# Moving 128 shared feed-forward channels into unused columns and rows of the experts' tail blocks

**Trace summary.** One profiled execution on the slowest core, in us unless ns is written; L12 is line 12 of the kernel. 1 busy time (PEld: TensorE's weight loads), 2 busy tenths in 40 slices (PEclk: granted clock), 3 DMA queues, 4 the chain that ended last, 5 costly groups with the idle time before them and its releaser, 6 DMA issues.

```text
span 974.5 us, 15054 instructions
## 1 busy us (share of the span) xinstructions
PE 929.7 (95%) x3748; PEld 676.5 (69%) x3748; DVE 738.6 (76%) x1018; ACT 591.8 (61%) x940; POOL 392.2 (40%) x323
## 2 busy tenths in 40 slices
PE   4898999899999999999999999999999999999996
PEld 3676666577777777777777777777777777777774
DVE  6799897577777777777777777777777777777775
ACT  3666666566656665666666665666666666666663
POOL 4666764433333333333333333333333333332221
PEclk9999999999999999999999999999999999999999
DMA  6200112422232224222322232223222322212223
GB/s 218 92 22 22 39 28 69 134 77 67 70 129 64 67 67 130 67 66 67 130 67 66 66 121 69 66 72 118 68 69 73 118 67 67 75 58 67 74 84 142
DMA packets 39791, 78.77 MB, mean 81 GB/s; under 512 B 4640, under 2 KB 6048, under 8 KB 39776
## 3 DMA queue, kind: packets, MB, share of 16 engines
q1 hardware_dynamic: 39200, 78.43, 27.1%
q10 hardware_dynamic: 576, 0.17, 0.1%
HBM read 70.06 MB, written 8.52 MB: 81 GB/s over the span
## 4 chain that ended last, share of the span: by engine, by line
PE 71%; DVE 9%; issue 7%; ACT 6%; POOL 4%; DMA 1%; DVEq 0%; SPq 0%; POOLq 0%; ACTq 0%
PE ps L356 71%; ACT arena_r L580 3%; POOL arena_r L1092 1%; DVE arena_r L958 1%; POOL arena_r L1097 1%; ACT arena_f L580 1%; ACT L642 1%; ACT arena_f L615 1%; DVE arena_f L831 1%; POOL arena_f L1042 1%; DVE arena_f L780 1%; DVE arena_r L1018 1%; DVE arena_f L1007 1%; DVE arena_f L1016 1%; DVE arena_f L985 1%
## 5 line engine op out<-in xcount | busy, mean ns | idle before, releaser
L580 ACT ACTIVATE arena_r<-arena_f 64x512 fp32r<-64x512 f32 (+4 forms) x490 | 310.3, 636 | 188.4 <-DVE arena_f L1007 97.2
L356 PE MATMUL ps<-h_split,arena_r 128*128 (+3 forms) x1056 | 277.4, 402 | 2.7 <-DVE h_split L824 2.4
L1131 POOL TENSOR_TENSOR arena_f<-arena_f 128x512 f32<-128x512 f32 x64 | 83.2, 1300 | 439.7 <-ACT arena_f L725 439.7
L356 PE MATMUL ps<-arena_r 128*128 128x512 f32 (+3 forms) x880 | 236.3, 403 | 9.8 <-DVE arena_r L807 5.0
L356 PEld LDWEIGHTS ps<-h_split,arena_r 128*128 128x128 f32 (+1 forms) x1056 | 192.2, 186 | 60.0 <-issue 13.7
L356 PEld LDWEIGHTS ps<-arena_r 128*128 128x128 f32 (+3 forms) x880 | 163.2, 188 | 63.8 <-issue 20.4
L356 PE MATMUL ps<-h_split,W_even 128*128 (+3 forms) x768 | 206.3, 404 | 0.3 <-DVE a_packed L875 0.3
L356 PE MATMUL ps<-arena_r,W_even 128*128 128x512 f32 (+5 forms) x640 | 172.0, 401 | 0.0
L356 PEld LDWEIGHTS ps<-h_split,W_even 128*128 128x128 f32 (+1 forms) x768 | 139.9, 186 | 44.6 <-issue 11.2
L356 PEld LDWEIGHTS ps<-arena_r,W_even 128*128 128x128 f32 (+5 forms) x640 | 118.9, 186 | 41.6 <-issue 12.6
L580 ACT ACTIVATE arena_f<-ps 64x512 f32<-64x512 f32 (+2 forms) x96 | 55.3, 576 | 126.3 <-PE ps L356 112.9
(11 more groups left out here) (97 smaller groups left out, 856.3 us busy)
## 6 DMA issues: line engine op xcount, KB each, us to landing
arena_f<-soft_scratch SPq DMA_DIRECT2D x128, 256.0 KB, 3.5
arena_r<-packed_scratch SPq DMA_DIRECT2D x192, 48.0 KB
arena_f<-soft_scratch SPq DMA_DIRECT2D x64, 128.0 KB
raw<-in_raw SPq DMA_DIRECT2D x8, 996.0 KB, 5.0
y<-in_xT SPq DMA_DIRECT2D x8, 512.0 KB, 4.0
out_T<-y SPq DMA_DIRECT2D x8, 512.0 KB, 3.5
packed_scratch<-arena_r SPq DMA_DIRECT2D x24, 128.0 KB
scales<-in_scale SPq DMA_DIRECT2D x8, 368.0 KB, 3.7
```

The lines of the kernel that those rows point to most:

```text
L356: mm = pe.matmul(out, lhsT, rhs, start=first and n == 0, stop=last and n == len(parts) - 1)
L580: return act.activation(out, in_, ACT.Copy)
L1131: pool.tensor_tensor(sC, sC, scl[cur.p], ALU.mult).then_inc(scC[cur.p], 1)
```

**Starting point.**

| | before |
|---|---|
| time, median of 3 runs | 978.48 us (975.23 to 979.11) |
| span of the profiled execution | 974.5 us |
| TensorE matmuls, busy | 929.7 us (95%) x3748 |
| VectorE, busy | 738.6 us (76%) |
| ScalarE, busy | 591.8 us (61%) |
| GpSimd, busy | 392.2 us (40%) |
| TensorE busy, 30 to 130 us (chunk stage) | 91.55 of 100 us |
| VectorE busy, 30 to 130 us | 88.34 of 100 us |
| TensorE busy, 430 to 530 us (unit stage) | 99.47 of 100 us |
| VectorE busy, 430 to 530 us | 75.93 of 100 us |

**Task.**

```python
def expert(muW, gW, gqa, gqb, gs, uW, uqa, uqb, us, dW, dqa, dqb, ds, w):
    xe = x + w @ muW.T
    gate = jax.nn.silu(_fused_linear(xe, gW, gqa, gqb, gs, w))     # 176 channels
    up = _fused_linear(xe, uW, uqa, uqb, us, w)
    return _fused_linear(gate * up, dW, dqa, dqb, ds, w)
outs = jax.vmap(expert, in_axes=(0,) * 13 + (1,))(mask_up_W, gate_W, ..., down_scale, soft)
y = jnp.einsum('fth,tf->th', outs, scalar).reshape(b, s, h)        # scalar: a router weight per expert
sh = jax.nn.silu(hidden_states @ sh_gate_W.T) * (hidden_states @ sh_up_W.T) @ sh_down_W.T   # 352 channels
return y + sh
```

**Change tried.** The shared network keeps 224 of its 352 channels as two blocks (96 and 128) in the chunk stage. Of the other 128, 16 go to each expert: their gate weights into columns 48 to 63 of the tail block, their up weights into columns 112 to 127, their down weights into rows 112 to 127 of the block that held 64 adapter rows and 48 tail rows. The tail block so uses all 128 columns and rows. The 16 channels take no router scale and no adapter; the scale now multiplies only the 48 tail rows, on VectorE, where it was a product over 128 partitions on GpSimd. Three small transfers per expert fetch the 16 channels' weights from `boot` into the gaps of `raw`, after the expert's own weights have landed there. The order of calls in the chunk stage changes as the diff shows.

```diff
+FOLD = KR - TAIL
 CW = KR + TAIL
+CF = 2 * KR
+KEPT = ISH - F * FOLD
-SB = [(0, ISH - 2 * P), (ISH - 2 * P, P), (ISH - P, P)]
+SB = [(0, KEPT - P), (KEPT - P, P), (KEPT, P)]
+NB = 2
-        TAILS = slice(KR, CW)
+        TAILS = slice(KR, CF)
+        OWN = slice(KR, KR + TAIL)
...
+            def load_fold(e):
+
+                e = real(e)
+                sp.wait_ge(split_in, e * 16 + 16)
+                up = boot[:, BSG:BSD].rearrange("p (k b g m) -> p k b g m", k=KH, b=NB + 1, g=2)
+                gaps = raw[:, 0:KH * XW].rearrange("p (k m) -> p k m", k=KH)[:, :, XC:XC + CF]
+                gaps = gaps.rearrange("p k (g m) -> p k g m", g=2)[:, :, :, TAIL:KR]
+                for k in range(KH):
+                    sp.dma_start(gaps[:, k], up[:, k, NB, :, bass.ds(e * FOLD, FOLD)]).then_inc(raw_in, 16)
+                sp.dma_start(raw[CW:CF, DN + H:DN + 2 * H],
+                             boot[bass.ds(e * FOLD, FOLD), BSD + NB * H:BOOT]).then_inc(raw_in, 16)
...
                 load_rest(e)
+                load_fold(e)
...
             def g_products(e, bank):
 
-                pe.wait_ge(raw_in, e * 48 + 48)
+                pe.wait_ge(raw_in, e * 80 + 80)
...
                 shared_up(c, 0)
                 if not first:
                     gather(c - 1)
-                    shared_down(c - 1, 2)
+                    shared_down(c - 1, 1)
...
                     h_products(c + 1)
-                shared_up(c, 2)
                 shared_down(c, 0)
-                if not first and not last:
-                    groups_to_rows(c - 1)
-                shared_down(c, 1)
-                if last:
+                if not first:
                     groups_to_rows(c - 1)
...
-                product(pad, [(ADt[0:CW, n.w, 1, :], tail2[0:CW, :]),
+                product(pad, [(ADt[:, n.w, 1, :], tail2[:, :]),
...
-                product(pC[0:CW, :], from_h(n, XC, CW), last=False)
+                product(pC, from_h(n, XC, CF), last=False)
...
-                r = slice(0, CW)
+                r = slice(0, CF)
...
             def phase1(c, first, last):
                 if not last:
                     h_high(c + 1)
-                shared_silu(c, 2)
                 if not first:
                     group_rows(c - 1)
-                shared_high(c, 2, first)
-                if not first:
                     group_rows_high(c - 1)
...
-                act.activation(sC[TAILS, :], pC[0:TAIL, :], ACT.Silu).then_inc(silC[n.p], 1)
+                act.activation(sC[TAILS, :], pC[0:KR, :], ACT.Silu).then_inc(silC[n.p], 1)
...
-                g_rows(high, e, Wt[wp][:, 1, QGA:QGA + P + CW], slice(XGA, XGA + P + CW), g3g_ok, bank)
+                g_rows(high, e, Wt[wp][:, 1, QGA:QGC + TAIL], slice(XGA, XC + TAIL), g3g_ok, bank)
+                g_rows(high, e, Wt[wp][:, 1, QGC + KR:QGC + KR + TAIL], slice(XC + KR, XC + KR + TAIL), g3c_ok, bank)
...
-                if not first:
-                    shared_mul(c - 1, 2)
...
                 with when(dve, t, (16,), more):
                     n = cur
+                    dve.wait_ge(scl_in[n.p], n.same * 16 + 16)
+                    dve.wait_ge(silC[n.p], n.now)
+                    dve.tensor_tensor(sC[OWN, :], sC[OWN, :], scl[n.p][OWN, :], ALU.mult).then_inc(scC[n.p], 1)
                     dve.wait_ge(scC[n.p], n.now)
...
-                shared_low(c, 2)
...
                 with when(pool, t, (16,), more):
-                    pool.wait_ge(scl_in[cur.p], cur.same * 16 + 16)
-                    pool.wait_ge(silC[cur.p], cur.now)
-                    pool.tensor_tensor(sC, sC, scl[cur.p], ALU.mult).then_inc(scC[cur.p], 1)
                     if prev is None:
                         group_rows_low(NCH - 1)
+                    pool.wait_ge(scl_in[cur.p], cur.same * 16 + 16)
                     pool.wait_ge(silA[cur.p], cur.now)
                     pool.tensor_tensor(sA, sA, scl[cur.p], ALU.mult).then_inc(scA[cur.p], 1)
```

More of the change, by code:

```diff
@@ L37 @@
 TAIL = I - P
+FOLD = KR - TAIL
 CW = KR + TAIL
+CF = 2 * KR
 ISH = 2 * I
-SB = [(0, ISH - 2 * P), (ISH - 2 * P, P), (ISH - P, P)]
+KEPT = ISH - F * FOLD
+SB = [(0, KEPT - P), (KEPT - P, P), (KEPT, P)]
+NB = 2
 ROUTER = slice(P - E // 2, P)
-assert SB[0][1] == ROUTER.start
-XA, XGA, XC, XUB, XW = 0, P, 2 * P, 2 * P + CW, 3 * P + CW
+assert SB[0][1] == ROUTER.start and F * FOLD == P
+XA, XGA, XC, XUB, XW = 0, P, 2 * P, 2 * P + CF, 3 * P + CF
 QB = KH * XW
-QGA, QGC, QUC, QUB = QB, QB + P, QB + P + CW, QB + P + 2 * CW
-QW = 2 * P + 2 * CW
+QGA, QGC, QUC, QUB = QB, QB + P, QB + P + CF, QB + P + 2 * CF
+QW = 2 * P + 2 * CF
 DN = QB + QW
@@ L60 @@
 SGW = 3 * 2 * P
+SGK = NB * 2 * P
 BW2, BSG, BSD = 0, KH * H, KH * H + KH * SGW
 BOOT = BSD + 3 * H
+RSG = KH * H
 CONSTS = P + 3
@@ L139, in build @@
         LEFT = 13 * CH - used - CH
-        (W2s, SGs, SDs, xcs, hSs, sfs) = carve(
-            RA, [2 * KH * H, 2 * KH * SGW, 2 * 3 * H, 2 * KH * CH, 3 * 2 * CH, 2 * CH])
+        (W2s, SGs, _, SDs, xcs, hSs, sfs) = carve(
+            RA, [2 * KH * H, 2 * KH * SGK, 2 * CH, 2 * NB * H, 2 * KH * CH, NB * 2 * CH, 2 * CH])
         W2s = W2s.rearrange("p (s k m) -> p s k m", s=2, k=KH)
         SGs = SGs.rearrange("p (s k m) -> p s k m", s=2, k=KH)
-        SDs = SDs.rearrange("p (s b m) -> p s b m", s=2, b=3)
+        SDs = SDs.rearrange("p (s b m) -> p s b m", s=2, b=NB)
         xcs = xcs.rearrange("p (s k t) -> p s k t", s=2, k=KH)
-        hSs = hSs.rearrange("p (b s t) -> p b s t", b=3, s=2)
+        hSs = hSs.rearrange("p (b s t) -> p b s t", b=NB, s=2)
         sfs = sfs.rearrange("p (s t) -> p s t", s=2)
@@ L158, in build @@
         invf, invn = ex[:, 0, :], ex[:, 1, :]
-        SDraw = FA[:, used:used + 3 * H]
+        SDraw = FA[:, used:used + NB * H]
         r2 = carve(RA, [CH] * 16 + [2 * SPLITW])
@@ L174, in build @@
         APK = slice(P - 32, P - 32 + 3 * K)
-        TAILS = slice(KR, CW)
+        TAILS = slice(KR, CF)
+        SGraw = raw[:, RSG:RSG + KH * SGK]
+        OWN = slice(KR, KR + TAIL)
         def sem(name):
@@ L185, in pairs @@
             return [[sem(n + "_even"), sem(n + "_odd")] for n in names.split()]
-        (q_in, consts_in, x_in, w2_in, sg_in, sd_in, raw_in, soft_out, y_out) = sems(
-            "q_in consts_in x_in w2_in sg_in sd_in raw_in soft_out y_out")
+        (q_in, consts_in, x_in, w2_in, sg_in, sd_in, split_in, raw_in, soft_out, y_out) = sems(
+            "q_in consts_in x_in w2_in sg_in sd_in split_in raw_in soft_out y_out")
         (inv_f, inv_n, inv_w, inv_c, onehot_ok, q_mm, q_ok) = sems("inv_f inv_n inv_w inv_c onehot_ok q_mm q_ok")
@@ L207, in build @@
         scA, scC, wexp_in, wdn_in, scl_in, pk_in, pka_in = pairs("scA scC wexp_in wdn_in scl_in pk_in pka_in")
-        (foldQ, foldR, piece_hi, piece_lo, adw_hi, adw_lo, g_mm, g_hi, a3_ok, g3g_ok, g3u_ok, zeros_ok) = sems(
-            "foldQ foldR piece_hi piece_lo adw_hi adw_lo g_mm g_hi a3_ok g3g_ok g3u_ok zeros_ok")
+        (foldQ, foldR, piece_hi, piece_lo, adw_hi, adw_lo, g_mm, g_hi, a3_ok, g3g_ok, g3c_ok, g3u_ok, zeros_ok) = sems(
+            "foldQ foldR piece_hi piece_lo adw_hi adw_lo g_mm g_hi a3_ok g3g_ok g3c_ok g3u_ok zeros_ok")
         def f32(v):
@@ L239, in _ @@
             sp.dma_start(raw[:, BW2:BSG], boot[:, BW2:BSG]).then_inc(w2_in, 16)
-            sp.dma_start(raw[:, BSG:BSD], boot[:, BSG:BSD]).then_inc(sg_in, 16)
-            sp.dma_start(SDraw, boot[:, BSD:BOOT]).then_inc(sd_in, 16)
+            sp.dma_start(SGraw.rearrange("p (k m) -> p k m", k=KH),
+                         boot[:, BSG:BSD].rearrange("p (k m) -> p k m", k=KH)[:, :, 0:SGK]).then_inc(sg_in, 16)
+            sp.dma_start(SDraw, boot[:, BSD:BSD + NB * H]).then_inc(sd_in, 16)
             def load_x(c):
@@ L252, in load_split @@
                 e = real(e)
-                sp.dma_start(raw[:, 0:SPLITW], raw_d[bass.ds(e * P, P), 0:SPLITW]).then_inc(raw_in, 16)
+                sp.dma_start(raw[:, 0:SPLITW], raw_d[bass.ds(e * P, P), 0:SPLITW]).then_inc(split_in, 16)
             def load_rest(e):
@@ L266, in _ @@
             load_rest(0)
-            with sp.Fori(3, NCH) as c:
+            with sp.Fori(3, 5) as c:
+                load_x(c)
+            load_fold(0)
+            with sp.Fori(5, NCH) as c:
                 load_x(c)
@@ L324, in _ @@
                     sp.wait_ge(soft_out, 64 * (NCH - 2))
-                    sp.wait_ge(sg_mm, 3 * NCH)
+                    sp.wait_ge(sg_mm, NB * NCH)
                     sp.wait_ge(wn_ok, NCH)
@@ L392, in shared_up @@
                 hh, hl = h_of(c)
-                pe.wait_ge(s_mul, c * 3 + b)
+                pe.wait_ge(s_mul, c * NB + b)
                 if b == 1:
@@ L403, in shared_down @@
                 n = SB[b][1]
-                pe.wait_ge(s_ahi, c * 3 + b + 1)
-                pe.wait_ge(s_alo, c * 3 + b + 1)
+                pe.wait_ge(s_ahi, c * NB + b + 1)
+                pe.wait_ge(s_alo, c * NB + b + 1)
                 if b == 0:
@@ L411, in shared_down @@
```

(64 more changed lines are left out.)

**Forecast.** TensorE was taken to set the unit stage's pace, and VectorE's serial work the end of each chunk. From 978.5 us, -12 + 6 - 3 + 2 = -7 us gave 971.5 us, range 962 to 980.

**Outcome.** Run time went up by 1.0%.

The changed kernel takes 986.67 us (median of 4 runs, 986.22 to 988.98) for 978.80 us before (median of 4 runs); the ratio of the runs is 1.0101, interval [1.0073, 1.013] (the two medians alone give 1.008). It is slower by about 1%, with 144 matmuls less. The kernel before was run again beside the experiments: 977.57 us (median of 14 runs, 974.67 to 980.65). The ratios and differences of the experiments go by that time.

What follows compares the result with a forecast made beforehand.

Steps and rivals of the forecast that it cites:

- The step that failed: Chunk stage: the third block's twelve up matmuls (3.01 us a chunk) precede TensorE's wait for VectorE's softmax, so no gain counted.
- eight shorter chunks: Chunk stage: each chunk of 19.64 us shortens by about 1.5 us, eight chunks by 12 us.
- The sum's contrary case: Whole kernel: wider loads cost 9 us, VectorE's chain gives nothing back, small transfers land late (14 us): 989.5 us.
- The six down matmuls on the path: Chunk stage: six down matmuls (1.64 us) precede the router transposes VectorE waits for; removal saves about 1.5 us a chunk.
- The wider weight loads: Unit stage: ten loads a unit take 188 ns against 174; 0.1 us a unit, +6 us over 64 units.
- The scale on VectorE: Unit stage tail: router scale moves from GpSimd (1.30 us) to VectorE (0.69 us), removing most of TensorE's wait: -3 us.
- The small transfers: Unit stage: three more transfers per expert, under 2 us of slack; +0.3 us for seven experts, +2 us.

**Why the prediction was wrong.**

**The main cause: TensorE, with less work per chunk, was granted less clock, and the work that VectorE waits for ran slower.** In the first stage, over eight chunks of tokens, the change takes 18 matmuls out of each chunk. The forecast was that a chunk so gets 1.5 us shorter; it got 0.95 us longer (20.56 us for 19.61). TensorE now waits 1.3 us ahead of a down product and 3.0 us for VectorE's softmax at the end of a chunk (1.6 us before). Its granted clock then lies at the lower of its two levels (1.2 and 2.4 GHz) for about a third of the stage: the mean from 40 to 165 us is 0.83, where it was 1.00. The shared network's up product, which comes next and which the router's transposes stand behind, takes 4.99 us for 3.0. Two runs show it from either side. With the twelve matmuls of the removed up product put back as idle work whose result nobody reads, the clock was 0.99, the wait 1.4 us, the chunk 18.4 us, and the kernel took 973.35 us for 986.67. With ten of the twelve left out of the kernel before, and nothing else changed, the clock was 0.91 and the time rose from 977.57 to 984.70 us. With the small transfers left out, or the router scale back on GpSimd, the chunk stage kept its low clock (0.83 from 130 to 170 us in both) and the time stayed at 984 us. The 14 runs of the kernel before go the same way: the fastest, 974.67 us, had a mean clock of 0.995, the slowest, 980.65 us, one of 0.986.

The chunk splits at TensorE's router transposes. Before the change:

```profile
75.62 0.63 PE L429 MATMUL ps<-consts,arena_f 128*72 128x128 f32 x4 [1.56 <-DVE arena_f L861]
...
82.55 0.66 PE L452 MATMUL ps<-consts,arena_f 128*128 128x128 f32 x4
...
95.23 0.63 PE L429 MATMUL ps<-consts,arena_f 128*72 128x128 f32 x4 [1.57 <-DVE arena_f L861]
```

From the group transposes (75.62) to the router transposes (82.55) TensorE's products set the pace; from there to the next group transposes (95.23) VectorE's chain does. The same two parts in all three kernels, from starts in the timeline:

| one chunk, us | before | changed | changed, with idle work |
|---|---|---|---|
| group transposes to router transposes | 6.93 | 8.04 | 6.36 |
| router transposes to next group transposes | 12.68 | 12.52 | 12.06 |
| together | 19.61 | 20.56 | 18.42 |

In the first part the changed kernel and the one with idle work run the same instructions; the clock makes 1.68 us of difference there. The 0.46 us in the second part come with it, and weren't isolated.

**The step that failed** is the sentence that the twelve matmuls "stand where TensorE afterwards waits for VectorE's softmax", and so count for nothing. Their time was rightly not counted as gain. But it was taken as if an engine's idle time cost nothing, and here the matmuls kept its clock up. In place of the 12 us that eight shorter chunks were to save, the last chunk ended 6.8 us later than before. The trace before had the sign: its clock was 1.00 from 40 to 165 us, where TensorE waited at most 1.6 us at a time, but 0.83 from 20 to 30 us, with waits of 2.4 and 2.0 us, and 0.91 from 170 to 190 us, where it waited 2.1 us for a transfer:

```profile
20.10 4.19 PE L356 MATMUL ps<-h_split,arena_r 128*128 128x512 f32 x12 [2.36 <-DVE h_split L824]
...
181.00 0.49 PE L356 MATMUL ps<-arena_r,a_packed 24*128 24x512 f32 x1 [2.14 <-DMA arena_r<-packed_scratch]
181.42 2.42 PE L356 MATMUL ps<-h_split,W_even 128*112 128x512 f32 x6
```

Twelve matmuls took 4.19 us there, and six took 2.42 us, where the same counts take 3.0 and 1.55 us at full clock. Asking what the matmuls behind a longer wait would cost would have brought the price. The Trainium skill, "TensorE: Matmul & The Clock Gate", section "HAM oscillation — how this bites in real kernels", describes a loop whose waits, there for transfers, make the clock fall in every turn, and advises to restructure it so that the engine stays at work. This trace agrees, with waits for VectorE: the clock fell in every full turn of the loop, and of two like products of one chunk the one behind the wait took 4.99 us, the other 3.05 us.

The sum's contrary case, 989.5 us, comes near the 986.67 us measured, but by luck: it was added up from 9 us for wider weight loads and 14 us for late transfers, and neither was found.

**The six down matmuls on the path: right in kind, smaller in size.** I counted 1.5 us a chunk. At full clock a chunk came to 18.42 us for 19.61, that is 1.2 us. Ahead of the router transposes only 0.57 us of the 1.5 came: TensorE gets there sooner, and then waits 0.57 us for VectorE. The other 0.62 us came in the second part; by what, wasn't isolated.

**The wider weight loads: 6 us counted, none found.** The second stage runs 64 units, one for each expert and chunk, and I let ten wider loads in each cost 0.1 us. A load of 128 columns takes 188 ns and one of 112 took 174 ns, in the traces as foretold. But a steady unit takes 11.95 us before and after. The ten matmuls of a unit took 2.59 to 2.62 us with the narrow loads and 2.60 to 2.63 us with the wide ones, from starts in the timeline. In the trace the loads run beside the matmuls (six narrow loads from 380.48 to 381.81 us, matmuls from 380.24 to 382.25 us); that the 14 ns lay in that overlap fits these times, and no run tested it apart.

**The scale on VectorE: 3 us of gain counted, none found.** VectorE's subtraction did fall from 1.79 to 0.69 us, as foretold, but TensorE's wait for VectorE at each of seven experts' ends rose from 0.54 to about 0.9 us. Steady units had no wait to lose. At an expert's end VectorE has one more operation to do ahead of the tail, the scale, which takes 1.31 us there for 0.69 elsewhere, and the last unit of an expert takes 12.92 us for 12.55. The unit before it got shorter, though: the two together take 24.88 us for 24.73. With the scale back on GpSimd they took 24.86 us, so where the scale is computed did not set their time.

**The small transfers: 2 us counted, about 0.5 found.** They land 1.1 us before TensorE reads them, and without them the units from the second to the 56th took 661.8 us for 662.4. That single run was 2.4 us faster as a whole; most of this lies ahead of the second unit, where its clock was higher (0.89 for 0.82), and whether the transfers have a part in it is not shown.

**What stays open.** From the adapter product of the first unit to the end the changed kernel takes about 3 us longer than before, and 0.9 us more are lost between the last chunk and that product. Of the 3 us, 1.0 us lies between the first two units, where the mean clock was 0.82 for 0.89 before; with ten matmuls a chunk left out of the kernel before, the clock there was 1.00 and the stretch took 11.90 us, for 13.25 before and 14.27 in the changed kernel. So this part varies with the clock as well. The other 1.9 us lie in the 54 units behind it. In single runs these units got about half a microsecond shorter without the transfers, and about as much with the scale on GpSimd; the rest was not isolated.

**What to carry to other kernels.**

Work taken from TensorE in a loop that another engine paces does not always come free: look at what wait it leaves, and at the granted clock that the trace shows after waits of that length, before counting the gain. If the loop's path has matmuls behind that wait, price them at the lower level too (here 4.99 us for 3.05). Where the clock falls, put useful work into the wait, which no run here tried, or keep the engine at work with matmuls that nobody reads; here those gave back 13 us, and turned a loss of 1% into a gain of 0.4%.

**What the runs showed of the hardware that was not expected.**

The clock fell in every chunk of the changed kernel from 40 to 165 us, with waits of 3.0 and 1.3 us a chunk (mean clock 0.83). With ten matmuls a chunk left out of the kernel before it fell behind each of six waits of 3.1 us (0.91). With idle work and a wait of 1.4 us it fell in one chunk of six (0.99), with 1.57 us in the kernel before in none (1.00). So the length of the one wait did not settle it alone. And leaving matmuls out, with nothing else changed, made a kernel slower (984.70 for 977.57 us).
